# A recurrent graph pass with more gate, argument and candidate buffers, and its norm's logarithm and exponential taken for two chunks at once

### What is the reference?

```python
h = jnp.maximum(_layernorm(x, axis=-1), 0.0)      # (x - mean) / sqrt(var + eps)
hstate = jnp.zeros_like(h); output = h
for _ in range(2):
    t = jnp.einsum('nd,rde->rne', output, weight)          # three relations
    msg = t[rel_type, src] * norm[:, None]
    swh = jax.ops.segment_sum(msg, dst, num_segments=N_NODES)
    hstate = _gru_cell(swh, hstate, w_ih, w_hh, b_ih, b_hh)
    output = hstate
# _gru_cell: r, z = sigmoid(...); n = tanh(i_n + r * h_n); (1 - z) * n + z * h
```

### Which lines change?

There are four gate buffers `e` in place of two, and two each of argument and candidate in place of one. The waits on them move back by as many chunks. The variances of two chunks lie side by side in one tile, and the logarithm and the exponential run once for both, in every second turn; the two table loads stand in those turns alone. Everything behind the variance lies one turn later than before, so that the pipeline has eight lags on VectorE in place of seven. The row of keep flags is loaded one lag further back, by a turn of its own.

```diff
-        mean, var, lnv, rstd = (s.sb(n, [P, TPC]) for n in ("mean", "var", "lnv", "rstd"))
+        mean = s.sb("mean", [P, TPC])
+        var, lnv, rstd = (s.sb(n, [P, 2, TPC]) for n in ("var", "lnv", "rstd"))
...
-        e = [s.sb(f"gru_e{u}", [P, TPC, P]) for u in range(2)]
-        arg, cand, part = (s.sb(n, [P, TPC, D]) for n in ("gru_arg", "gru_cand", "gru_part"))
+        e = [s.sb(f"gru_e{q}", [P, TPC, P]) for q in range(4)]
+        part = s.sb("gru_part", [P, TPC, D])
+        arg, cand = ([s.sb(f"{n}{u}", [P, TPC, D]) for u in range(2)] for n in ("gru_arg", "gru_cand"))
...  ScalarE
-                    if k5:
-                        if not k5.first:
-                            act.wait_ge(kept.out_ready, k5.n - 2)
-                        act.wait_ge(m["gates_done"], k5.n)
-                        act.activation(e[k5.u][:], gates[k5.u][:, :, 0:P], ACT.Sigmoid).then_inc(m["sigmoids"], 1)
+                    if k6:
+                        if not k6.round:
+                            act.wait_ge(kept.out_ready, k6.n - 4)
+                        act.wait_ge(m["gates_done"], k6.n)
+                        act.activation(e[k6.q][:], gates[k6.u][:, :, 0:P], ACT.Sigmoid).then_inc(m["sigmoids"], 1)
...
-                    if k6:
-                        if not k6.start:
-                            act.wait_ge(kept.out_ready, k6.n - 1)
-                        act.wait_ge(m["arg_ready"], k6.n)
-                        act.activation(cand[:], arg[:], ACT.Tanh).then_inc(m["tanh_done"], 1)
-                    load_ln_exp(nc, act)
-                    if k1:
-                        if not k1.start:
-                            act.wait_ge(m["weighed"], k1.n - 1)
+                    if k7:
+                        if not k7.first:
+                            act.wait_ge(kept.out_ready, k7.n - 2)
+                        act.wait_ge(m["arg_ready"], k7.n)
+                        act.activation(cand[k7.u][:], arg[k7.u][:], ACT.Tanh).then_inc(m["tanh_done"], 1)
+                    if k1 and k1.u:
+                        load_ln_exp(nc, act)
+                        if not k1.first:
+                            act.wait_ge(m["weighed"], k1.n - 2)
                         act.wait_ge(m["summed"], k1.n)
                         act.activation(lnv[:], var[:], ACT.Ln, bias=c.eps[:, 0:1], scale=1.0 / D).then_inc(m["logged"], 1)
-                        act.wait_ge(m["logged"], k1.n)
+                        act.wait_ge(m["logged"], k1.t + 1)
                         act.activation(rstd[:], lnv[:], ACT.Exp, scale=-0.5).then_inc(m["scaled"], 1)
...
-                    load_set(nc, act, SIGMOID_SET)
+                    if k1 and k1.u:
+                        load_set(nc, act, SIGMOID_SET)
...  VectorE
-                    if k5:
-                        if not k5.start:
-                            dve.wait_ge(m["tanh_done"], k5.n - 1)
-                        dve.wait_ge(m["sigmoids"], k5.n)
-                        reset = step(dve.tensor_tensor(arg[:], e[k5.u][:, :, 0:D], gates[k5.u][:, :, 3 * D:4 * D], ALU.mult))
+                    if k6:
+                        if not k6.first:
+                            dve.wait_ge(m["tanh_done"], k6.n - 2)
+                        dve.wait_ge(m["sigmoids"], k6.n)
+                        reset = step(dve.tensor_tensor(arg[k6.u][:], e[k6.q][:, :, 0:D], gates[k6.u][:, :, 3 * D:4 * D], ALU.mult))
...
-                        dve.wait_ge(m["scaled"], k2.n)
+                        dve.wait_ge(m["scaled"], k3.t + 1)
```

More of the change, by code:

```diff
@@ L2114, in _, with body @@
             def _(sp):
-                def body(k, _1, _2, _3, _4, _5, _6, _7, old):
+                def body(k, _1, k2, _3, _4, _5, _6, _7, _8, old):
                     if k:
@@ L2119, in body @@
                         sp.dma_start(x2[k.q][:], edge_rows(x2e, k)[:, :, 0:D]).then_inc(x2_loaded[k.q], 16)
[L2120 to L2123, removed]
+                    if k2:
+                        if not k2.round:
+                            hold(sp, m["acc_ready"], k2.n - 4)
+                        sp.dma_start(keep[k2.q][:], dram["keep_d"][bass.ds(k2.i * CE, CE)].rearrange("(a f) -> a f", a=1).to_broadcast([D, CE])
+                                     ).then_inc(keep_loaded[k2.q], 16)
                     if old:
@@ L2127, in _ @@
                 sp.dma_start(g_rows[c.NCH * CE:c.NCH * CE + 1, :], c.quiet[0][0:1, :]).then_inc(quiet_stored, 16)
-                slots(sp, c.NCH, 8, body)
+                slots(sp, c.NCH, 9, body)
                 sp.wait_ge(quiet_stored, 16)
@@ L2139, in _, with body @@
                 load_set(nc, act, SIGMOID_SET)
-                def body(k0, k1, k3, k5, k6):
-                    if k5:
-                        if not k5.first:
-                            act.wait_ge(kept.out_ready, k5.n - 2)
-                        act.wait_ge(m["gates_done"], k5.n)
-                        act.activation(e[k5.u][:], gates[k5.u][:, :, 0:P], ACT.Sigmoid).then_inc(m["sigmoids"], 1)
[L2147 to L2150, removed]
+                def body(k0, k1, k4, k6, k7):
+                    if k6:
[3 more added lines that the diff above has]
+                        act.activation(e[k6.q][:], gates[k6.u][:, :, 0:P], ACT.Sigmoid).then_inc(m["sigmoids"], 1)
+                    if k4:
+                        if not k4.start:
+                            act.wait_ge(m["msg_done"], k4.n - 1)
+                        act.wait_ge(m["turned"], k4.n)
@@ L2170, in body @@
                         act.activation(sq[:], cen[k0.q][:], ACT.Square).then_inc(m["squared"], 1)
-                    load_set(nc, act, SIGMOID_SET)
-                slots(act, c.NCH, 6, lambda k0, k1, k2, k3, k4, k5, k6: body(k0, k1, k3, k5, k6))
+                    if k1 and k1.u:
+                        load_set(nc, act, SIGMOID_SET)
+                slots(act, c.NCH, 7, lambda k0, k1, k2, k3, k4, k5, k6, k7: body(k0, k1, k4, k6, k7))
             @block.vector
@@ L2184, in _, with body @@
                 step = Steps(dve, m["even_step"], m["odd_step"])
-                def body(k0, k1, k2, k3, k5, k7):
+                def body(k0, k1, k3, k4, k6, k8):
                     if k1:
-                        if not k1.start:
-                            dve.wait_ge(m["logged"], k1.n - 1)
+                        if not k1.first:
+                            dve.wait_ge(m["logged"], k1.t)
                         dve.wait_ge(m["squared"], k1.n)
[L2191 to L2196, removed]
+                        dve.tensor_reduce(var[:, k1.u, :], sq[:], AX, ALU.add).then_inc(m["summed"], 1)
+                    if k8:
+                        if not k8.start:
+                            dve.wait_ge(kept.out_ready, k8.n - 1)
+                        dve.wait_ge(m["tanh_done"], k8.n)
+                        parted = step(dve.tensor_tensor(part[:], e[k8.q][:, :, D:P], cand[k8.u][:], ALU.mult))
                     if k0:
@@ L2202, in body @@
                         added = step(dve.tensor_tensor(x3[:], rows.buf[k0.q][:], x2[k0.q][:], ALU.add))
-                    if k7:
-                        if not k7.round:
-                            dve.wait_ge(g_stored[k7.q], 16 * k7.r)
+                    if k8:
+                        if not k8.round:
+                            dve.wait_ge(g_stored[k8.q], 16 * k8.r)
                         step.ended(parted)
-                        dve.tensor_tensor(kept.out[k7.q][:], cand[:], part[:], ALU.subtract).then_inc(kept.out_ready, 1)
+                        dve.tensor_tensor(kept.out[k8.q][:], cand[k8.u][:], part[:], ALU.subtract).then_inc(kept.out_ready, 1)
                     if k0:
@@ L2222, in body @@
                         dve.scalar_tensor_tensor(cen[k0.q][:], rows4(mean[:]), -1.0 / D, x3[:], ALU.mult, ALU.add).then_inc(m["centered"], 1)
-                    if k2:
-                        if not k2.start:
-                            dve.wait_ge(m["hm_ready"], k2.n - 1)
-                        dve.wait_ge(m["scaled"], k2.n)
-                        dve.tensor_tensor(w[:], c.wrel[:, bass.ds(k2.i * TPC, TPC), :],
-                                          rstd[:].unsqueeze(2).to_broadcast([P, TPC, c.NREL]), ALU.mult).then_inc(m["weighed"], 1)
@@ L2229, in body @@
-                    if k5:
-                        step.ended(reset)
[L2231 to L2235, removed]
+                    if k3:
+                        if not k3.start:
+                            dve.wait_ge(m["hm_ready"], k3.n - 1)
+                        dve.wait_ge(m["scaled"], k3.t + 1)
+                        dve.tensor_tensor(w[:], c.wrel[:, bass.ds(k3.i * TPC, TPC), :],
+                                          rstd[:, k3.u, :].unsqueeze(2).to_broadcast([P, TPC, c.NREL]), ALU.mult).then_inc(m["weighed"], 1)
@@ L2236, in body @@
+                    if k6:
+                        step.ended(reset)
```

(37 more changed lines are left out.)

### Where does the old version spend its time?

How to read it: one execution, slowest core, us unless ns; L and a number is a source line. 1 busy time by engine, 2 the same in 40 slices (tenths; PEclk the granted TensorE clock), 3 DMA queues, 4 the chain that set the end, 5 groups by cost and what they waited for, 6 DMA issues and landing times. The chain is left out here.

```text
span 6557.2 us, 85933 instructions
## 1 busy us (share of the span) xinstructions
PE 4111.0 (63%) x15111; PEld 2125.2 (32%) x15111; DVE 4689.3 (72%) x9073; ACT 3313.6 (51%) x5670; POOL 4496.8 (69%) x4877
## 2 busy tenths in 40 slices
PE   0101555555489997899976777765777677777600
PEld 0000211111144443666643333332444344444300
DVE  5884888888689998666745555555777676666667
ACT  1111444444367775788866666665777533333200
POOL 4777888888766663655648888886666477777733
PEclk9999999999999998899978888887999887788755
DMA  2442222222266665999944444442333233333378
GB/s 86 137 152 57 79 76 76 76 73 75 64 160 173 172 173 144 165 190 192 196 103 118 111 116 113 111 118 70 80 78 79 58 71 70 70 71 69 67 310 315
DMA packets 949965, 773.07 MB, mean 118 GB/s; under 512 B 661200, under 2 KB 727709, under 8 KB 945876
## 3 DMA queue, kind: packets, MB, share of 16 engines
q1 hardware_dynamic: 819859, 614.72, 32.0%
q0 software_dynamic: 125504, 131.83, 13.3%
q10 hardware_dynamic: 4512, 25.60, 1.0%
HBM read 472.43 MB, written 310.28 MB: 119 GB/s over the span
## 5 line engine op out<-in xcount | busy, mean ns | idle before, releaser
L205 ACT ACT_TABLE_LOAD x621 | 796.7, 1283 | 139.4 <-PEq L66 128.9
L918 POOL DMA_INDIRECT l_rows<-x,l_num x392 | 444.3, 1133 | 148.8 <-issue 93.6
L954 POOL DMA_INDIRECT x<-l_out,l_snum x392 | 472.4, 1205 | 106.5 <-issue 90.0
L954 POOL DMA_INDIRECT m<-l2s_out,l2s_snum x392 | 437.6, 1116 | 151.2 <-issue 105.5
L1159 POOL DMA_INDIRECT pre_src_rows<-in_x,all_idx_src x392 | 397.4, 1014 | 164.5 <-issue 130.4
L918 POOL DMA_INDIRECT l_rows<-in_x,l_num x392 | 432.0, 1102 | 105.8 <-issue 90.7
L918 POOL DMA_INDIRECT l3a_rows<-m,l3a_num x392 | 397.7, 1014 | 144.8 <-issue 93.5
L918 POOL DMA_INDIRECT l2s_rows<-vc_rows,l2s_num x392 | 417.3, 1065 | 106.3 <-issue 95.2
L918 POOL DMA_INDIRECT l_rows<-eo,l_num x392 | 386.3, 985 | 147.5 <-issue 96.4
L954 POOL DMA_INDIRECT xg<-l3b_out,l3b_snum x392 | 394.9, 1007 | 111.8 <-issue 90.6
L918 POOL DMA_INDIRECT l3b_rows<-g_rows,l3b_num x392 | 386.2, 985 | 106.3 <-issue 92.1
(11 more groups left out here) (407 smaller groups left out, 13621.4 us busy)
## 6 DMA issues: line engine op xcount, KB each, us to landing
l_far<-far_d SPq DMA_DIRECT2D x196, 256.0 KB, 3.7
xg<-l2s_bg_row SPq DMA_DIRECT2D x97, 512.0 KB, 3.8
dl_xin<-xg SPq DMA_DIRECT2D x31, 1600.0 KB
l2s_bg_x<-x SPq DMA_DIRECT2D x97, 260.0 KB, 3.1
x<-ts_row SPq DMA_DIRECT2D x31, 812.5 KB, 4.4
l_keep<-keep_d SPq DMA_DIRECT2D x196, 128.0 KB
xs<-l_xT SPq DMA_DIRECT2D x98, 256.0 KB
hs<-l_hT SPq DMA_DIRECT2D x98, 256.0 KB, 3.1
```

What stands on the lines that cost most here:

```text
L205: act.add_instruction(mybir.InstLoadActFuncSet(name=nc.get_next_instruction_name(), ins=[], outs=[], act_func_set_id=which))
L918: pool.indirect_dma_start(self.buf[k.q][:, j, at:at + w], None, table, bass.IndirectOffsetOnAxis(ap=self.num[k.q][:, m, j:j + 1], axis=0)) ...
L954: pool.indirect_dma_start(self.table, bass.IndirectOffsetOnAxis(ap=self.num[k.q][:, j:j + 1], axis=0), self.out[k.q][:, j, 0:self.cols], N ...
```

### How long did it take before?

| what | value |
|---|---|
| time, median of three runs | 6562.67 us (6551.64 to 6565.39) |
| profiled execution's own time / its span | 6559.05 us / 6557.2 us |
| busy over the whole span: TensorE, VectorE, ScalarE, GpSimd | 63%, 72%, 51%, 69% |
| first recurrent pass: first and last square of a chunk start at | 4512.4 us, 5152.8 us |
| busy in 80 us of that pass (4860 to 4940): TensorE, VectorE, ScalarE, GpSimd | 61.07, 60.51, 63.41, 51.37 us |
| granted TensorE clock, share of the 16 DMA engines in those 80 us | 1.00, 0.35 |
| GpSimd early in the pass: first gather of one chunk and of the next start at | 4534.89 us, 4539.97 us |
| last subtraction of the pass starts, next stage's first row | 5181.75 us, 5187.58 us |

### What did the forecast say?

A loop of tanh, VectorE's round, sigmoid and copies bounds the first recurrent pass; opening it saves 88 to 98 us over 98 chunks, an added turn costs about 5 us, so 90 us off: 6473 us, range 6452 to 6515.

### What happened to the run time?

The edit saved 1.6% of the run time.

The changed kernel takes 6464.2 us (median of four runs, 6449.81 to 6465.97) and the kernel before, over all runs beside it, 6564.03 us (6551.64 to 6567.78). The ratio is 0.9844, with a 95% interval of 0.9832 to 0.9856: 99.8 us less by the medians.

What follows compares the result with a forecast made beforehand.

Steps and rivals of the forecast that it cites:

- One loop sets the pitch: First recurrent pass: tanh, nearly the whole VectorE round, sigmoid, two copies and tanh again set the 6.60 us between chunks.
- All three parts help: First recurrent pass: added argument, candidate and gate buffers open both loop ends; paired table loads spare ScalarE 1.28 us a chunk.
- The sum: First recurrent pass: 0.9 to 1.0 us saved in each of 98 chunks, about 5 us for an added turn; 90 us off.
- The loop of gates, two products and scan: Loop through TensorE, expected to set the new pitch: 5.37 us of work plus hand-overs, about 5.7 us a chunk.
- The added turn: Longer pipeline in the first recurrent pass: about 5 us more, partly regained because the drain loads no tables.
- The gathers stand back at 5.1 us a chunk: First recurrent pass: gathers take about 5.1 us a chunk when nothing holds them, below the expected 5.7 us pitch.
- The strongest way to slower: ScalarE's bunched norm work lags VectorE's weighing: paired turns 8.7 us, others 5.0, about 6592 us; slower had chance 0.03.

### Why was the prediction right?

The main cause of the measured outcome is the four gate buffers. With nothing but them put into the kernel before, it took 6453.49 us where the kernel before took 6560.31 (ratio 0.9831, interval 0.9811 to 0.9851), as much as the whole change gains (0.9844, interval 0.9832 to 0.9856); with the rest of the change and only two gate buffers it took 6550.66 us (0.9984, interval 0.9972 to 0.9996). The forecast was 6473 us, 90 less than before; the changed kernel took 6464.2 us, 99.8 less.

*One loop sets the pitch, and it is no engine's own work.* Right. Before the change VectorE stood 1.62 us a chunk before the reset product until the tanh had come, and ScalarE 1.30 us before the sigmoid until VectorE had put out the state; both engines had free time in every turn. Let the sigmoid wait for a gate buffer that was free two chunks earlier, and the pitch of the chunks falls from 6.60 to 5.52 us. The Trainium skill, Perfetto Trace Analysis, section Optimization Strategy, says that the same gap repeated through a stretch of the kernel, on the engine that should be saturated, can mean too little room for the next tile, by the count of buffers or the size of tiles. The traces agree, on ScalarE, the busiest engine there (63.41 of 80 us): the gap of 1.30 us before the sigmoid came in all 81 turns of 540 us, and it went with two buffers more.

*All three parts help: both ends of the loop are opened, and ScalarE sheds 1.28 us of table loads a chunk.* This step was too generous. The sigmoid's end alone gave the whole gain. The tanh's wait hung on it, since the sigmoid and the copies stand ahead of the tanh in ScalarE's order: with the gate buffers alone it fell from 1.62 to 0.11 us. With two gate buffers, the second argument and candidate buffer and the paired norm together gave 6.48 us, since a row without the tanh (scan, subtraction, sigmoid, copies, products, scan), which the forecast did not name, is 6.50 us long by itself. The paired norm alone gave 6.63 us and 6563.85 us, no gain; unpairing it in the changed kernel raised ScalarE's busy time from 56.3 to 77.4 of 80 us and left the pitch at 5.55 us and the time at 6455.68. The argument and candidate buffers were not added by themselves, so their share is known only beside two gate buffers and the paired norm: 6.63 to 6.48 us.

*The sum: 0.9 to 1.0 us a chunk and one added turn of about 5 us, 90 us in all.* The mechanism held and two terms were a little off, both the same way. The loop of gates, two products and scan was put at about 5.7 us, with hand-overs of 0.15 us in two or three places on top of the durations of 5.37 us; measured from start to start it is 1.41 + 1.90 + 1.00 + 1.21 = 5.52 us: two hand-overs of 0.14 us stand in it, to the gates and to the scan, but in the trace the groups of matmuls overlap by 0.07 us twice. The pitch over the pass is 5.54. That is 1.06 us a chunk, 102.7 us over 97 steps. The added turn was to cost 5 us less what the drain, the turns behind the last new chunk, gets back; it cost 1.4: from the last square to the next stage's first load it took 36.2 us in place of 34.8. As forecast, fewer tables are loaded there, 2 in place of 13, and the last turns are shorter; that the loads are the reason was not tested.

*The gathers stand back at 5.1 us a chunk.* Too low as a limit, without a price here. That was GpSimd's free pace in a stretch where VectorE was still starting up. When the second message product, 1.00 us of the loop, was left out of the changed kernel, GpSimd came to 5.50 us a chunk with no wait for another engine, VectorE waited for gathered rows, and the pitch fell only from 5.54 to 5.48 us (one run, 6441.56 us beside 6543.45 for the kernel before): a second limit stood 0.06 us behind the first.

*The strongest way to slower: the bunched norm work falls behind VectorE's weighing.* It did not happen. The logarithm's wait for the weighing was 3.6 us in 440, and ScalarE's copies ended a microsecond before the product that reads them.

### What carries over to other kernels?

When two engines each wait for the other once a turn and neither is full, look for the buffer that closes the ring, and try the one that is freed last on its own first: here one added pair of buffers did the work, and beside it the other parts of the change added nothing that can be measured. Work taken off ScalarE, which waited every turn, mostly made its wait longer; ask what ends such a wait. And before the next step is planned, take a piece out of the loop that is left: here the next limit was 0.06 us a chunk away.

### What did the runs show of the hardware?

GpSimd's small copy of the next gather's indices, 0.19 us before the change, takes 0.45 us on the average after it and 0.56 with the gate buffers alone:

```profile
L906 POOL COPY l3a_num<-all_idx_src 128x4 int32 x68 | 13.1, 193 | 50.3 <-DVEq L2211 50.2
...
L906 POOL COPY l3a_num<-all_idx_src 128x4 int32 x79 | 35.8, 453 | 0.4
...
L906 POOL COPY l3a_num<-all_idx_src 128x4 int32 x80 | 44.9, 561 | 0.4
```

In the traces, from 4560 to 5040 us, it ends within 0.08 us after VectorE's subtraction ends: in 81 of 84 copies of the changed kernel, all 88 with the gate buffers alone, but only 1 of 74 in the kernel before. In one turn the subtraction ends at 4868.29 us and the copy, of 0.42 us, at 4868.33; in the next the copy starts earlier beside the subtraction, takes longer, and again ends 0.04 us after it:

```profile
4873.37 0.55 POOL L906 COPY l3a_num<-all_idx_src 128x4 int32 x1
4873.47 0.41 DVE L2211 TENSOR_TENSOR l3a_out<-l3a_gru_cand,l3a_gru_part 128x256 f32<-128x256 f32 x1
```

So the copy now falls beside VectorE's run of product, sum and subtraction, and comes out at that run's end.

The Trainium skill, SBUF — State Buffer, section SBUF: two separate sides, says that VectorE and GpSimd share one pair of ports, held by one of them for a whole instruction, also by a VectorE operation with two inputs in SBUF against a GpSimd operation that reads SBUF. The ends of these copies agree with that; no run here took the VectorE operations away, so the cause is read from the times and not shown. In the changed kernel the longer copy brings GpSimd's turn to that of VectorE: its rows there come to (319.5 + 86.2 + 35.8 + 0.4)/80 = 5.52 us a chunk with no wait for another engine, and would come to about 5.3, an estimate from the same rows with the copies at 0.19 us. So that 5.52 is no measure of what the gathers need. Without the second product the copies took 0.20 us, but the gathers themselves 1.05 us each in place of 1.00, and GpSimd came to 5.50 us another way. What lengthened the gathers stays open.
